# A fused macaron transformer block: no maxima by way of ACT and POOL, row loads two slots later

## The chip, the cores and the metric

One core of a Trainium2 chip runs the whole program. The metric is device time in microseconds, the median of several executions; the profile is of one of them. PE is TensorE, DVE VectorE, ACT ScalarE, POOL GpSimd, and SP the engine that issues most DMAs.

## The reference

For x of 4096 tokens by 256 features, in float32:

```
x = x + 0.5 * ffn(layernorm(x))
x = x + attention(layernorm(x))     # 16 heads of 16 features, causal, softmax
x = x + 0.5 * ffn(layernorm(x))
```

`ffn` expands to 1024 features, applies ten butterfly stages, GELU, ten more stages, and contracts to 256. Attention is

```
Q, K, V = x WQ, x WK, x WV          # per head, 16 wide
scores = Q K^T / 4, masked to the causal part
out = softmax(scores) V, then WO
```

## The kernel before

The butterflies are folded into two dense matrices at the start. Then eight tiles of 512 tokens pass through the first ffn and the Q, K, V projections (0 to 378 us), the attention loop follows (378 to 1723 us), and the second ffn with the output projection ends the program.

**The attention loop.** A head has 36 chunks: pairs of a query tile j and a key tile c <= j, 512 by 512, in the order j = 5, 4, 3, 2, 1, 0, 6, 7 and, for each j, c from j down to 0. A chunk has four units, so a head has 144 and the loop 2304. For unit u the kernel makes two things.

- The scores of 128 keys against 512 queries, transposed (keys on the partitions), in one of three PSUM banks (L1348). ACT takes the exponential (L774), POOL masks the diagonal blocks (L610), and PE multiplies by the values (L1364), some units later. The negated row maximum is no separate subtraction: it stands as two more rows in the query tile `QT`, against two rows of ones in `KT`, so the score comes out with the maximum taken off.
- The row maxima themselves, which therefore must be known before. They are computed 23 chunks (92 units) ahead: while PE does the scores of unit u, it does the plain product for the maximum of item u + 92 (128 queries against 512 keys, L1238) in one of four other banks, and DVE reduces it to one column of `MXP` (L1018; with a mask at L1014 for the items with j = c, which are 128 to 512 wide). A bank is free for item u + 4 when item u is reduced.

PE's program runs in groups of three units: score and maximum of each of the three, then the value products of three earlier units. A score waits for the exponential of the unit three before it.

**Copied maxima.** Of the items, those with index 1 modulo 12 in their head and j != c (109 in all) take another way. ACT copies the bank to SBUF (`copy_maxima`, L786), POOL folds the 512 columns to 256 with three instructions (subtract, relu, add: L622, L624, L626), and three groups later DVE reduces the 256 (`final_maximum`, L1083). The copies go to memory that the projection stage stages its stores from, so ACT waits once, ahead of the first copy, until those stores have landed.

**The negated maxima.** When all items of the first four row tiles (j = 5, 4, 3, 2) of a head are reduced, and again when those of the other four are, DVE negates the maximum over chunks, splits it into two parts and transposes them into `MT` (`split_step`, L965 to L974). SP's `load_m` waits for that and issues four DMAs of 4 KB (L474) that put the rows into `QT`. The first score of the head, and the first score with j = 1, wait for them (`m_ld`).

**SP's order.** SP runs through slots s, one for each chunk, from -23 on. At a slot it issues, in this order: `load_m(i)` for the i whose `split_slot(i)` is s - 1; if the maxima item chunk s + 23 has j = 7 or c = 0, a wait for that chunk's maxima products and the loads of the next head's K (two DMAs, L455 and L456) or Q (two DMAs, L462 and L463) for the maxima; if chunk s has j = 7 or c = 0, a wait for its scores and the same loads for the scores; then the stores of sums. It has no other order: what waits holds all behind it. For the first four row tiles of head h, `split_slot` is 36h - 5, so `load_m` stands ahead of slot 36h - 4; for the other four it is 36h + 13 and stands ahead of slot 36h + 14. Chunk 36h is the head's first.

Of the kernel before, what the change touches and what calls it, by code (L numbers as in the profile page):

```python
# [32 lines left out]
NT = S // TILE  # L33
NB = S // P
BT = TILE // P
# [19 lines left out]
NU = len(UNITS)  # L55
UNIT_N = H * NU
GROUP = 3
# [3 lines left out]
S_BANKS = 3  # L61
P_BUFFERS = 8
C_BUFFERS = 6
FOLD_WIDTHS = (256,)
FOLD_STEPS = 3 * len(FOLD_WIDTHS) - 1


# [8 lines left out]
MX0_FIRST = (BT - 1) * BT  # L76
LAST_LEFT = len(MX0[NT - 2]) - 4
SLICE = 2 * 16
COPIED = frozenset(m for m in range(NU) if m % 12 == 1)
WO_AT, XT_AT = (24, 25, 26, 28), 37  # L80
O_BUFFERS = 3
Q32 = 32
# [9 lines left out]
def place(j):  # L92

    return (j + 2) % NT
# [6 lines left out]
def program(nc, x, w_exp_t, up_w, outer, down_w, w_con, b_con, down_b, wq, wk, wv, wo, out):  # L101
    ctx = ExitStack()
    with ctx:
# [3 lines left out]
        def sem(name):  # L107
            return ctx.enter_context(nc.semaphore(name))
# [48 lines left out]
        def bank(b, n=512):  # L157
            return PS[:, b * 512:b * 512 + n]
# [80 lines left out]
        parts_out = [sem(f"parts_out{i}") for i in range(4)]  # L239
# [115 lines left out]
        def unit(u):  # L355

            h, i = divmod(u, NU)
            return h, i // BT, *UNITS[i]
# [4 lines left out]
        def ends_tile(u):  # L363

            _, _, _, c, k = unit(u)
            return c == 0 and k == BT - 1
# [13 lines left out]
        def max_item(u):  # L380

            return u + MX_AHEAD

        def copied(u):

            _, _, j, c, _ = unit(max_item(u))
            return u < MX_UNITS and j != c and max_item(u) % NU in COPIED

# [13 lines left out]
        def split_items(i):  # L402

            h, grp = divmod(i, 2)
            first, last = (LAST[ORDER[FIRST_ROWS - 1]] + 1) * BT if grp else 0, NU if grp else (
                LAST[ORDER[FIRST_ROWS - 1]] + 1) * BT
            return [h * NU + m - MX_AHEAD for m in range(first, last) if h * NU + m >= MX_AHEAD]

        def split_group(i):
            return split_items(i)[-1] // GROUP + 1  # L410
# [4 lines left out]
        def mx_bank(u):  # L415
            return MAX_BANKS[u % len(MAX_BANKS)]
# [16 lines left out]
        def _(sp):  # L433
# [81 lines left out]
                sp.wait_ge(parts_out[w], 16 * (NT + 1))  # L515

            def split_slot(i):
                return (split_group(i) + 2) * GROUP // BT - 2

            for s in range(-AHEAD, H * NCH + 3):  # L520

                for i in range(1, 2 * H):
                    if split_slot(i) == s - 1:
                        load_m(i)
                h, n = divmod(s + AHEAD, NCH)
                j, c = CH[n] if h < H - 1 else (0, 1)
                if j == NT - 1 or c == 0:
                    sp.wait_ge(mx_ps, max(h * NMX + BT * (n + 1), AHEAD * BT))
                    sp.sem_inc(passed[3], 1)
                    if j == NT - 1:  # L530
                        load_k(NK, h + 1, c, ld_nk[c])
                    if c == 0:
                        load_q(NQ, h + 1, j, ld_nq[j])

                h, n = divmod(s, NCH)
                j, c = CH[n] if 0 <= h < H - 1 else (0, 1)
                if j == NT - 1 or c == 0:
                    sp.wait_ge(st_ps, (h * NCH + n + 1) * BT)
                    sp.sem_inc(passed[3], 1)
                    if j == NT - 1:  # L540
                        load_k(CK, h + 1, c, ld_ck[c])
                    if c == 0:
                        load_q(CQ, h + 1, j, ld_cq[j])
                for h, j in tile_ended(s - 2):
                    store_sums(h, j)
                for h, j in tile_ended(s - 3):
                    if h == H - 1 and RANK[j] < 2:
                        load_sums(RANK[j])
# [15 lines left out]
        def _(pool):  # L564
# [39 lines left out]
            def mask(u):  # L604
                _, _, j, c, kb = unit(u)
                if j == c:
                    pool.wait_ge(exp_done, u + 1)
                    pool.sem_inc(passed[0], 1)
                    tri = PB[u % P_BUFFERS][:, kb * P:(kb + 1) * P]
                    nc.gpsimd.affine_select(out=tri, in_=tri, compare_op=ALU.is_ge, fill=0.0, base=0,  # L610
                                            pattern=[[1, P]], channel_multiplier=-1).then_inc(masked, 1)

            def fold(u):
# [4 lines left out]
                steps = FOLD_STEPS * n  # L618
                for k, w in enumerate(FOLD_WIDTHS):
                    done = steps + 3 * k  # L620
# [5 lines left out]
                    last = nc.gpsimd.tensor_tensor(c[:, 0:w], d, c[:, 0:w], ALU.add)  # L626
                    if w != FOLD_WIDTHS[-1]:
                        last.then_inc(fold_step, 1)
# [34 lines left out]
        def _(act):  # L663
# [67 lines left out]
            def take_v(t, blocks=range(BT)):  # L731
                for b in blocks:
                    act.wait_ge(v_ps, t * BT + b + 1)
                    nc.scalar.activation(V[:, t * BT + b, :, 0:DH],
                                         y_bank(b).rearrange("p (h v) -> p h v", v=DH), ACT.Copy
                                         ).then_inc(v_ev, 1)

            for t in range(NT + 1):
# [26 lines left out]
                if t and t != NT - 1:  # L765
                    take_v(t - 1)

            def exponential(u):
                _, _, j, c, k = unit(u)
                q0 = P * k if j == c else 0  # L770
                if u >= P_BUFFERS:
                    act.wait_ge(pv_done, u - P_BUFFERS + 1)
                act.wait_ge(st_ps, u + 1)
                nc.scalar.activation(PB[u % P_BUFFERS][:, q0:TILE], bank(u % S_BANKS)[:, q0:TILE],  # L774
                                     ACT.Exp, scale=1.0 / DH ** 0.5).then_inc(exp_done, 1)

            def copy_maxima(u):

                n = COPY_N[u]
                if n == 0:  # L780
                    for w in range(1, 4):
                        act.wait_ge(parts_out[w], 16 * (NT + 1))
                if n >= C_BUFFERS:
                    act.wait_ge(mx_red, RED_N[COPIES[n - C_BUFFERS]])
                act.wait_ge(mx_ps, max_item(u) + 1)
                nc.scalar.activation(COPY[n % C_BUFFERS], bank(mx_bank(u)), ACT.Copy).then_inc(mx_copied, 1)  # L786
# [9 lines left out]
            for g in range(GROUP_N):  # L796
                for u in group_units(g):
                    exponential(u)
                for u in items_in(g):
                    if copied(u):  # L800
                        copy_maxima(u)
                for u in VALUES_IN[g]:
                    if ends_tile(u):
                        take_sums(u)
# [11 lines left out]
        def _(dve):  # L816
# [262 lines left out]
            def final_maximum(u):  # L1079

                _, n, j, c, qs = unit(max_item(u))
                dve.wait_ge(mx_folded, COPY_N[u] + 1)
                nc.vector.tensor_reduce(MXP[:, BT * place(j) + qs, c:c + 1], COPY[COPY_N[u] % C_BUFFERS][:, 0:FOLD_WIDTHS[-1]],  # L1083
                                        AX.X, ALU.max).then_inc(mx_red, 1)
# [394 lines left out]
```

## Time and profile before

| | |
|---|---|
| median of 3 runs | 1938.48 us (1936.29 to 1940.48) |
| the profiled execution | 1940.48 us |
| its span, first to last instruction | 1938.7 us |
| mean granted TensorE clock | 0.993 |
| PE, DVE, ACT, POOL busy | 1888.6, 1633.7, 1420.4, 564.2 us |
| maxima reduced from PSUM, 512 wide / masked / by way of a copy | 1683 / 512 / 109 |

An engine's busy time is the union of its instructions, so a queue of overlapping instructions counts once. The end of a matmul is modelled, so a PE that shows as busy isn't PE at its peak. The difference of 1.8 us between the execution and its span lies outside the instructions.

### The profile page before, as it was taken

How to read it: one execution, taken by the hardware profiler on the slowest of the kernel's cores; microseconds unless marked ns; L12 is line 12 of the kernel's file. 1: busy time of each engine (PE TensorE's matmuls, PEld its weight loads, DVE VectorE, ACT ScalarE, POOL GpSimd, SP SyncE). 2: the span in 40 equal slices, each digit the busy share in tenths (PEclk: the TensorE clock that was granted, in tenths of full speed). 3: DMA queues.
4: the chain of work that ended last, by engine and by line, in shares of the span. 5: the costliest groups of instructions: out<-in, count | busy, mean ns of one | idle time of the engine just before them, and what ended most of it. 6: DMA issues, size and time to landing. Idle time of an engine off the chain costs nothing.

```text
span 1938.7 us, 62648 instructions
## 1 busy us (share of the span) xinstructions
PE 1888.6 (97%) x24312; PEld 1306.9 (67%) x24312; DVE 1633.7 (84%) x3630; ACT 1420.4 (73%) x2887; POOL 564.2 (29%) x1063
## 2 busy tenths in 40 slices
PE   4999999899999999999999999999999999999999
PEld 3777777666666666666666666666666666679998
DVE  7745566599999999999999999999999999746763
ACT  4412222389998999989899998999999899874443
POOL 3100000032332323232233323323233232225444
PEclk8999999999999999999999999999999999999999
DMA  7111112221121211112121221211112111102110
GB/s 201 48 57 52 52 59 78 71 56 43 43 55 43 51 47 46 46 42 55 42 50 44 47 50 43 52 45 50 42 42 56 42 51 35 55 26 66 66 44 23
DMA packets 82841, 102.43 MB, mean 53 GB/s; under 512 B 16753, under 2 KB 45169, under 8 KB 82545
## 3 DMA queue, kind: packets, MB, share of 16 engines
q1 hardware_dynamic: 81920, 98.03, 18.7%
q8 instruction: 193, 3.16, 0.7%
q14 instruction: 104, 0.84, 0.1%
q10 hardware_dynamic: 624, 0.40, 0.1%
HBM read 68.46 MB, written 29.36 MB: 50 GB/s over the span
## 4 chain that ended last, share of the span: by engine, by line
PE 91%; DVE 4%; DMA 2%; ACT 1%; SPq 1%; issue 1%; POOL 0%; POOLq 0%; ACTq 0%; DVEq 0%
PE PS L1364 31%; PE PS L1348 30%; PE PS L1238 9%; PE PS L1215 7%; PE PS L1185 6%; PE PS L1412 5%; PE PS L1293 1%; PE PS L1151 1%; DMA k_parts<-OA 1%; PE PS L1209 1%; DVE BNS L833 1%; DVE OA L886 1%; DMA PG<-w_exp_t 1%; ACT OA L685 0%; POOL QT L654 0%
## 5 line engine op out<-in xcount | busy, mean ns | idle before, releaser
L774 ACT ACTIVATE PG<-PS 128x512 f32<-128x512 f32 (+3 forms) x2304 | 1136.8, 565 | 110.7 <-PE PS L1348 78.6
L1018 DVE TENSOR_REDUCE MXP<-PS 128x1 f32<-128x512 f32 x1683 | 1040.0, 682 | 35.4 <-PE PS L1238 28.6
L1238 PE MATMUL PS<-KT,QT 48*128 48x512 f32 (+3 forms) x2304 | 770.7, 431 | 3.4 <-DVE MXP L1018 2.3
L1348 PE MATMUL PS<-QT,KT 50*128 50x512 f32 (+3 forms) x2304 | 736.2, 423 | 3.4 <-ACT PG L774 3.0
L1364 PE MATMUL PS<-PG,VH 128*17 128x128 f32 x16896 | 652.3, 275 | 0.1
L1364 PEld LDWEIGHTS PS<-PG,VH 128*17 128x17 f32 x16896 | 433.1, 97 | 197.6 <-issue 181.8
L1348 PEld LDWEIGHTS PS<-QT,KT 50*128 50x128 f32 x2304 | 361.9, 184 | 277.2 <-ACT PG L774 206.2
L1238 PEld LDWEIGHTS PS<-KT,QT 48*128 48x128 f32 x2304 | 365.1, 184 | 34.2 <-issue 14.3
L1014 DVE CUSTOM_DVE_ANT_0 PS<-PS,MASK 128x128 f32<-128x128 f32 (+3 forms) x512 | 242.4, 512 | 40.7 <-PE PS L1238 38.2
L610 POOL TENSOR_SCALAR_AFFINE_SELECT PG<-PG 128x128 f32<-128x128 f32 x512 | 144.9, 294 | 395.0 <-ACT PG L774 384.6
L703 ACT ACTIVATE PG<-PS,GB 128x512 f32<-128x512 f32 x128 | 90.4, 707 | 174.2 <-PE PS L1185 174.2
L622 POOL TENSOR_TENSOR OA<-OA 128x256 f32<-128x256 f32 x109 | 80.1, 735 | 298.2 <-ACT OA L786 298.2
L982 DVE TENSOR_TENSOR X<-PS,X 128x256 f32<-128x256 f32 x96 | 40.5, 423 | 136.8 <-PE PS L1215 91.2
L1215 PE MATMUL PS<-MD,PG 128*128 128x256 f32 x512 | 121.0, 387 | 2.2 <-DVE X L982 1.4
L589 POOL TENSOR_TENSOR X<-X,OB 128x1024 f32<-128x1024 f32 x16 | 38.3, 2394 | 283.6 <-DVE XN L886 257.1
L601 POOL COPY VH<-V 128x68 f32<-128x68 f32 x128 | 30.6, 242 | 273.9 <-PE PS L1364 192.9
L654 POOL TENSOR_TENSOR QT<-PG,KT 128x512 fp32r<-128x512 f32 x64 | 85.8, 1374 | 82.4 <-ACT PG L703 82.4
L1215 PEld LDWEIGHTS PS<-MD,PG 128*128 128x128 f32 x512 | 94.0, 190 | 21.3 <-issue 5.9
L1185 PE MATMUL PS<-XTH,MU 128*128 128x512 f32 x256 | 104.6, 408 | 3.5 <-DVE MUL L952 1.6
L1185 PE MATMUL PS<-XTH,MUL 128*128 128x512 f32 x256 | 101.0, 394 | 0.0
L1185 PE MATMUL PS<-XTL,MU 128*128 128x512 f32 x256 | 100.9, 394 | 0.0
L624 POOL TENSOR_SCALAR OA<-OA 128x256 f32<-128x256 f32 x109 | 92.3, 846 | 9.5
(115 smaller groups left out, 1536.2 us busy)
## 6 DMA issues: line engine op xcount, KB each, us to landing
QT<-q_parts SPq DMA_DIRECT2D x256, 64.0 KB
KT<-k_parts SPq DMA_DIRECT2D x256, 64.0 KB
q_parts<-OA SPq DMA_DIRECT2D x16, 512.0 KB, 2.8
QT<-q_parts SPq DMA_DIRECT2D x256, 32.0 KB
k_parts<-OA SPq DMA_DIRECT2D x16, 512.0 KB, 5.4
KT<-k_parts SPq DMA_DIRECT2D x256, 32.0 KB
o_parts<-OS SPq DMA_DIRECT2D x128, 64.0 KB
OA<-o_parts SPq DMA_DIRECT2D x32, 256.0 KB
```

Of the source, the lines that this page charges most:

```text
L610: nc.gpsimd.affine_select(out=tri, in_=tri, compare_op=ALU.is_ge, fill=0.0, base=0, pattern=[[1, P]], channel_multiplier=-1).then_inc(mask ...
L624: nc.gpsimd.tensor_scalar(d, d, 0.0, None, ALU.max).then_inc(fold_step, 1)
L703: nc.scalar.activation(G[:, b, :], src, ACT.Gelu, bias=GB[:, b:b + 1]).then_inc(gelu_done, 1)
L774: nc.scalar.activation(PB[u % P_BUFFERS][:, q0:TILE], bank(u % S_BANKS)[:, q0:TILE], ACT.Exp, scale=1.0 / DH ** 0.5).then_inc(exp_done, 1)
L1014: nc.vector.tensor_tensor_reduce(out=s, in0=s, in1=MASK[:, 3 * P - qs * P:3 * P - qs * P + w], scale=1.0, scalar=-3e38, op0=ALU.add, op1=A ...
L1018: nc.vector.tensor_reduce(dst, bank(b), AX.X, ALU.max).then_inc(mx_red, 1)
L1185: last = mm(dst, w[:, k, b * P:(b + 1) * P].bitcast(f32r), x[:, k, :].bitcast(f32r), start=(k == 0 and x is XTH and w is MU), stop=(k == D ...
L1215: last = mm(y_bank(b, y), lhs[:, k, b * P:(b + 1) * P], rhs[:, k, :], start=(k == 0), stop=(k == nk - 1))
L1238: mm(bank(4 + qs % 2 if b is None else b, w), q[0:SC, (BT * place(j) + qs) * P:(BT * place(j) + qs + 1) * P].bitcast(f32r), k[0:SC, c * TI ...
L1348: mm(bank(u % S_BANKS)[:, q0:TILE], kt[0:SM, kb * P:(kb + 1) * P].bitcast(f32r), qt[0:SM, place(j) * TILE + q0:(place(j) + 1) * TILE].bitc ...
L1364: last = mm(O_SUM[qs * Q32:qs * Q32 + DV, :], VH[:, c * BT + kb, :], PB[u % P_BUFFERS][:, qs * P:(qs + 1) * P], start=(j == c and kb == 0) ...
L1412: last = mm(y_bank(b, y), g[:, i, cols].bitcast(f32r), w[:, i, :].bitcast(f32r), start=(i == 0 and w is MDH and g is GH), stop=(i == HB - ...
```

## The change

`COPIED` becomes empty, so no maximum goes by ACT and POOL. `FOLD_WIDTHS` gets a second entry. `split_slot` is two larger, so both row loads of a head stand two slots later in SP's program. ACT's wait for the stores moves from the first copy to a place ahead of the first exponential.

```diff
-FOLD_WIDTHS = (256,)
+FOLD_WIDTHS = (256, 128)
 FOLD_STEPS = 3 * len(FOLD_WIDTHS) - 1
...
-COPIED = frozenset(m for m in range(NU) if m % 12 == 1)
+COPIED = frozenset(())
...
             def split_slot(i):
-                return (split_group(i) + 2) * GROUP // BT - 2
+                return (split_group(i) + 2) * GROUP // BT
...
                 if t and t != NT - 1:
                     take_v(t - 1)
 
+            for w in range(1, 4):
+                act.wait_ge(parts_out[w], 16 * (NT + 1))
+
             def exponential(u):
...
                 n = COPY_N[u]
-                if n == 0:
-                    for w in range(1, 4):
-                        act.wait_ge(parts_out[w], 16 * (NT + 1))
                 if n >= C_BUFFERS:
```

## Rows read from the trace of the kernel before

**Rows 1.** Table of stretches, one head: PE, PEld, DVE, ACT, POOL busy; clock; DMA.
```profile
885.70:969.30 83.60, 83.60 (x1348) 53.36 (x1344) 81.53 (x185) 76.14 (x160) 27.05 (x61) 1.00 0.19 47
```

**Rows 2.** Groups by line and shape, DVE: count, busy, mean ns, idle before, releaser.
```profile
L1018 DVE TENSOR_REDUCE MXP<-PS 128x1 f32<-128x512 f32 x1683 | 1040.0, 682 | 35.4 <-PE PS L1238 28.6
...
L1083 DVE TENSOR_REDUCE MXP<-OA 128x1 f32<-128x256 f32 x109 | 44.6, 409 | 0.0
```

**Rows 3.** Waits from 467.4 to 1638.4, fourteen heads: total us, times, longest.
```profile
PEld PS L1348 <- ACT PG L774: 177.8, 831, 0.3
...
DVE PS L1014 <- PE PS L1238: 16.4, 56, 0.4
...
PEld PS L1238 <- DVE MXP L1018: 5.2, 28, 0.2
```

**Rows 4.** Timeline of DVE in a head: start, us, instruction, [idle before <-releaser].
```profile
877.31 0.69 DVE L1018 TENSOR_REDUCE MXP<-PS 128x1 f32<-128x512 f32 x1
877.91 0.17 DVE L972 TENSOR_TENSOR MP<-NEGM,MP 128x16 fp32r<-128x16 f32 x1
...
884.09 6.27 DVE L1018 TENSOR_REDUCE MXP<-PS 128x1 f32<-128x512 f32 x10
...
898.54 0.43 DVE L1014 CUSTOM_DVE_ANT_0 PS<-PS,MASK 128x256 f32<-128x256 f32 x1 [0.28 <-PE PS L1238]
...
900.38 6.84 DVE L1018 TENSOR_REDUCE MXP<-PS 128x1 f32<-128x512 f32 x11
907.15 0.41 DVE L1083 TENSOR_REDUCE MXP<-OA 128x1 f32<-128x256 f32 x1
907.47 3.79 DVE L1018 TENSOR_REDUCE MXP<-PS 128x1 f32<-128x512 f32 x6
```

**Rows 5.** Timeline of all engines at the start of head 0.
```profile
375.87 0.60 SPq L474 DMA_DIRECT2D QT<-MT  x1
...
377.92 0.49 PE L1348 MATMUL PS<-QT,KT 50*128 50x512 f32 x1
...
378.45 1.43 ACT L774 ACTIVATE PG<-PS 128x512 f32<-128x512 f32 x4
...
384.89 0.60 ACT L786 ACTIVATE OA<-PS 128x512 f32<-128x512 f32 x1 [3.74 <-DMA k_parts<-OA]
...
386.03 0.79 PE L1348 MATMUL PS<-QT,KT 50*128 50x512 f32 x1 [3.05 <-ACT PG L774]
...
392.13 0.50 PE L1348 MATMUL PS<-QT,KT 50*128 50x512 f32 x1
```

**Rows 6.** Timeline of PE around the start of head 6, and inside it.
```profile
873.48 0.50 PE L1238 MATMUL PS<-KT,QT 48*128 48x512 f32 x1
...
880.57 0.50 PE L1238 MATMUL PS<-KT,QT 48*128 48x512 f32 x1
...
885.67 0.49 PE L1348 MATMUL PS<-QT,KT 50*128 50x512 f32 x1
...
927.62 0.50 PE L1348 MATMUL PS<-QT,KT 50*128 50x512 f32 x1
```

**Rows 7.** Table of stretches, columns as in rows 1: a projection tile's gap, head 0's start.
```profile
280.00:283.00 3.00, 1.61 (x12) 1.25 (x11) 1.67 (x6) 0.69 (x1) 0.00 (x0) 1.00 0.00 0
...
386.00:392.00 6.00, 5.97 (x60) 3.35 (x60) 4.10 (x7) 4.07 (x8) 1.89 (x3) 0.50 0.31 74
```

**Rows 8.** Timeline of SP's DMA issues around the start of head 6, and inside it.
```profile
874.10 0.62 SPq L462 DMA_DIRECT2D QT<-q_parts  x1
...
878.82 2.64 SPq L474 DMA_DIRECT2D QT<-MT  x4
...
884.01 0.60 SPq L462 DMA_DIRECT2D QT<-q_parts  x1
...
886.35 0.60 SPq L455 DMA_DIRECT2D KT<-k_parts  x1
...
920.52 2.64 SPq L474 DMA_DIRECT2D QT<-MT  x4
```

## The prediction, made before the changed kernel ran

> **What bounds the kernel now.** I read the table of stretches first [rows 1]. The attention loop fills the span from 378 to 1723 us, and one of its sixteen heads lasts 83.6 us, again and again. In it PE shows as busy all the time, DVE for 81.5 us, ACT for 76.1 and POOL for 27. A busy PE is modelled, so the table alone doesn't say whether PE or DVE sets the pace.
>
> The list by shape [rows 2] says what DVE does: 512-wide reductions straight from PSUM, and 109 reductions of 256 folded columns. The waits inside 14 whole heads [rows 3] are all short: PE waits 178 us for the exponentials, never over 0.3 us at a time, which is the turn from one group to the next; it waits 5.2 us for DVE to free a bank, and DVE waits 16.4 us for PE ahead of the short masked reductions. Nobody waits for a DMA. So PE and DVE hold each other in turn through four PSUM banks.
>
> The timeline of DVE [rows 4] gives prices. A reduction shows as 0.69 us but the next instruction starts 0.60 us later (877.31 to 877.91), so in a queue it costs 0.60. The folded one costs 0.32 (907.15 to 907.47). Eleven 512-wide reductions and one folded one, so twelve units with one copy among them, take from 900.38 to 907.47: 7.09 us, or 1.77 for a group of three. Without a copy DVE wants 3 x 0.60 = 1.80 for three units, and PE does the three groups of 880.57 to 885.67 in 1.70 each [rows 6]; those have masked items, where DVE is quick. DVE is thus the tighter engine on unmasked items and PE on masked ones, and the copies stand among the former.
>
> **The change, part by part.**
>
> *The copies go.* 109 items lose an ACT copy of 0.60 us and three POOL instructions, and DVE reduces 512 columns where it reduced 256. POOL is busy a third of a head, so its part is worth nothing. With `COPIED` empty no fold runs, and the second width in `FOLD_WIDTHS` is dead text, worth zero. DVE's extra is 109 x (0.60 - 0.32) = 30 us, some 2.0 per head. The Trainium skill (VectorE: DVE Perf Modes, "The TRN2 errata — SBUF-src ops pay a fixed extra latency per instruction") prices a PSUM source at 120 cycles plus the width and an SBUF source at 58 plus the width, at 0.96 GHz. By that the difference would be 0.33 us an item and the extra 36 us, an estimate; the trace's starts say 0.28.
>
> How much of the 30 shows? Where twelve units with a copy take 7.09 us, twelve reductions take 7.20: 0.11 more, not 0.28, since the copy left DVE short of work just behind it. Where masked items follow, DVE waits 0.28 at one place (898.54 [rows 4]), which swallows one whole difference. Of the seven copies in a head I count three of the first kind (0.3 us) and four of the second (about 0); ACT, freed of 7 x 0.60 us, may give back 0.1. I take +0.2 us per head, 3 us in all. The bounds: all 30 us, if nothing is hidden; and a gain, if DVE's whole idle time in a head goes (83.6 - 81.5 = 2.1), and with it the 0.08 that each reduction from an empty pipe costs more (five such waits a head in rows 3, up to fifteen with the shorter ones, 1.2 us): 81.5 - 1.2 + 2.0 = 82.3 against 83.6, so -1.3 per head.
>
> *ACT's wait moves ahead of the first exponential.* Before, it stands ahead of the first copy. ACT had made six exponentials by then, waited 3.74 us for a store and went on at 384.89 [rows 5]. After, the first exponential, which ran at 378.45, can't start before 384.89. PE has three banks for scores, so it stops after three units where it now gets through nine. It restarts at about 385.5, when the first exponential of 0.60 us is done, instead of 386.03, and two groups behind. The clock was at 0.50 between 386 and 392 [rows 7], and two groups took 392.13 - 386.03 = 6.1 us [rows 5]. I take the clock to rise at the same 392; then two groups are left to do at full clock, 2 x 1.7 less the 0.5 of the earlier restart: +2.8 us, once. Bounds: 0.6 (one exponential, if the rest is caught up) and 6.1 (both at half clock).
>
> *The row loads move two slots back.* I think this is the part that decides. `load_m` brings the negated row maxima into the query tile, and the first score of a head waits for it. By the formula the loads for the first four row tiles of head h stand in SP's program ahead of slot 36h - 4 before, and ahead of slot 36h - 2 after. SP is one queue. Moved past slots -4 and -3 (counted from the head's start), they stand behind slot -3's waits, for the maxima of chunk 20 of the next head and the scores of chunk -3, and behind its four K and Q loads. The last of those maxima is that of unit -9, a 512-wide masked one, at 880.57 for 0.50 us; the head starts at 885.67 [rows 6]. Then:
> - the maximum ends at 881.07; SP wakes 0.12 later (a maximum that ended at 873.98 let it issue at 874.10, rows 6 and 8 together, the same kind of wait): 881.19;
> - the four loads of slot -3: 884.01 to 886.35 for the same four in the kernel before [rows 8], 2.34 us: 883.53;
> - four small loads of maxima, 2.64 us together [rows 8], the last 0.61 of them, so it starts 2.03 on: 885.56;
> - its landing. No view gives it for these loads. Above: ahead of head 0 the last was issued at 375.87 and the first score ran at 377.92, so 2.05 us or less [rows 5]. Below: the 0.6 of the issue itself. I take 1.8, near the only row that shows one: 887.36.
>
> The need is at 885.67, so PE stands 1.7 us at the start of each head. Before, the same loads were issued from 878.82 on, the last at 880.85, and landed by 882.9, with 2.8 us to spare; nothing hides them now. Queued behind PE's wait are the head's scores and its maxima, so DVE is next. It holds four unmasked reductions from 884.09 [rows 4] and is done at 886.5. The first new maximum ends at 887.36 + 0.50, so DVE stands for 1.4 us, and as it is the tighter engine in the eighteen unmasked units that follow, that is what the head loses. Bounds: 0.2 (a landing in 0.6) and 1.9 (all of PE's, with a landing of 2.05). Fifteen heads (1 to 15) make 21 us, 3 to 29.
>
> The loads for the other four row tiles also move two slots, past slot 14, whose scores are done by then and whose two loads take 1.2 us, part of which SP stood idle. They started at 920.52, would start at about 920.8, land by 924.9, and are needed at 927.62 [rows 6, 8]: nothing, with 2.7 us of cover; each microsecond later than that would cost one per head. The K and Q loads that stood behind the row loads come earlier, not later.
>
> The sum: 3 + 2.8 + 21 = 27 us. The profiled execution took 1940.48 us (span 1938.7), 2 us above the median of the three, 1938.48. So 1967 for it, 1965.5 by the median; I give 1966.
>
> **The rivals.**
>
> *The row loads are in time.* Then SP would have to reach them 1.7 us sooner, or PE the head's start 1.7 later. For it: DVE lags more without the copies and may push the head's start back. Against it: the wait for unit -9 is program order, and the same three groups, masked ones, lie between it and the head in either kernel. It leaves 3 + 2.8: 1944, between 1940 and 1949, part of it no measurable change.
>
> *Faster.* The row loads are in time and the copies' own disturbance was the larger cost: ACT's 0.60 us copy delays exponentials, which PE waits for at 831 turns [rows 3], and DVE's idle time goes. The floor is -1.3 x 15 + 2.8 = -17 us, so 1921; halfway between it and no gain per head it is 1932. It decides once the loads land by 885.67 and more than 0.2 us per head of DVE's waits vanish beyond the added work. Against it: the waits behind masked items come from PE, which has no less to do.
>
> *DVE pays in full as well.* 21 + 2.8 + 30: 1992. For it: DVE is busy for 81.5 of 83.6 us. Against it: the 7.09 us above.
>
> *PE's clock falls at each head's start.* The clock was at 0.50 for six microseconds after PE had stood 3.05 us ahead of 386.03, but is 1.00 in a stretch of 3 us at a projection tile's start, of which PE is busy 1.61 [rows 5, 7]. If 1.7 us were enough, two groups would take 6.1 us and not 3.4, so 2.7 more per head, 40 us: 2006. The Trainium skill (TensorE: Matmul & The Clock Gate, "What's actually happening") has the gate drop to 1.2 GHz when the array has been idle and lift it when it has been busy. By that rule a stall in every head could cost this much; the trace agrees on both levels, 0.50 and 1.00, and rows 7 speak for a gap this short passing.
>
> **How the numbers follow.** Row loads late, as in the sum (1955 to 1976): 0.63. DVE in full as well: 0.08. Clock: 0.06. Loads in time: 0.17, of it 0.05 within 0.2% and 0.12 slower. Faster: 0.06. 0.2% (3.9 us) is about what a measurement of this kernel can tell from no change. So faster 0.06, same 0.05, slower 0.89. The range leaves out the clock case, the faster one and the lower part of "in time", 1943 to 1992; the likeliest case's own is 1955 to 1976.
>
> **What the changed profile would show.** PE waiting ahead of the scores' line for a DMA of `MT`, 15 times, 1 to 2 us each; DVE idle for 1.4 us just after; heads of 85.2 us, not 83.6; 109 more 512-wide reductions; SP's four small loads behind two pairs of K and Q loads and starting 2 us before the head; ACT's first exponential at about 384.9. I am wrong if heads last 83.6 with no such wait, if they last 88 with a clock below 1.00, or if DVE shows no gap in a head that still grows by 3 us.

## The result: 3.85% slower, and the profile after

The changed kernel takes 2011.9 us (2010.7 to 2019.8, 4 runs) against 1939.2 in the same comparison: a ratio of 1.0385, interval 1.0356 to 1.0414. The forecast was 1966 and its range ended at 1992. The profiled execution took 2005.3 us, 64.8 more than the one shown of before.

The waits of the changed kernel have a row that before had nowhere (us in total, times, longest):

```profile
PE PS L1348 <- DMA QT<-MT: 34.8, 15, 2.9
```

That is the forecast wait, at all fifteen heads, but 2.3 us each and not 1.7. At the start of head 5, SP's timeline, against [rows 8]:

```profile
816.52 0.60 SPq L462 DMA_DIRECT2D QT<-q_parts  x1
...
818.34 0.41 SPq L456 DMA_DIRECT2D KT<-k_parts  x1
818.79 2.64 SPq L474 DMA_DIRECT2D QT<-MT  x4
821.55 0.62 SPq L455 DMA_DIRECT2D KT<-k_parts  x1
```

and PE's, against [rows 6]:

```profile
820.23 0.85 PE L1364 MATMUL PS<-PG,VH 128*17 128x128 f32 x24
823.70 0.46 PE L1348 MATMUL PS<-QT,KT 50*128 50x512 f32 x1 [2.62 <-DMA QT<-MT]
...
825.39 0.79 PE L1238 MATMUL PS<-KT,QT 48*128 48x512 f32 x1
...
828.38 0.79 PE L1348 MATMUL PS<-QT,KT 50*128 50x512 f32 x1
...
831.35 0.79 PE L1348 MATMUL PS<-QT,KT 50*128 50x512 f32 x1
```

and DVE's, against [rows 4]:

```profile
819.42 2.48 DVE L1018 TENSOR_REDUCE MXP<-PS 128x1 f32<-128x512 f32 x4
824.24 3.86 DVE L1018 TENSOR_REDUCE MXP<-PS 128x1 f32<-128x512 f32 x6 [2.35 <-PE PS L1238]
829.24 1.89 DVE L1018 TENSOR_REDUCE MXP<-PS 128x1 f32<-128x512 f32 x3 [1.14 <-PE PS L1238]
```

Read them together. The four small loads start at 818.79, behind the Q and K loads of slot -3. PE would have gone on at about 821.0 and goes on at 823.70. The last load was issued 2.03 after the first, at 820.82, so it took nearly 2.9 us to release PE. DVE works off its four reductions and stands for 2.35. What follows is new: from 825.4 on a 512-column product shows 0.79 us and not 0.50, and three units take 2.97 (828.38 to 831.35) and not 1.7. PE's granted clock has fallen from 1.00 to 0.50 of full speed ("half clock" below), and now DVE stands again, 1.14 us, behind a slow PE.

The table of stretches, whole heads of the changed kernel (columns as in [rows 1]):

```profile
468.90:559.40 90.50, 88.01 (x1344) 55.29 (x1345) 83.19 (x184) 73.24 (x152) 10.89 (x40) 0.94 0.17 43
...
737.20:823.70 86.50, 83.85 (x1344) 53.58 (x1345) 82.80 (x184) 73.20 (x152) 10.90 (x40) 1.00 0.18 46
...
1089.10:1175.30 86.20, 83.88 (x1344) 53.53 (x1344) 82.79 (x184) 73.19 (x152) 10.88 (x40) 1.00 0.18 46
1175.30:1264.30 89.00, 86.61 (x1346) 54.77 (x1346) 83.04 (x184) 73.23 (x152) 10.91 (x40) 0.96 0.16 44
```

In eleven of heads 1 to 14 the clock is below 1.00, in heads 4, 8 and 14 it isn't. The last two rows each hold one stall of about 2.36 us (at their ends) and differ in the clock. The windows are rounded to 0.1 us; from first score to first score these heads last 86.23 and 88.93 us, so 2.7 apart. Take the stall from a head at full clock and 83.9 is left, against 83.65 before.

That gives the account of the 64.8 us: PE stands for 34.8; fifteen heads are 0.23 longer otherwise, 3.5; head 0, without the stall at its end, took 92.3 against 89.5 in the trace of before, 2.8; the loop began 3.5 earlier than in the profile of before (its start lay between 374.4 and 378.3 in all the traces of this study, whatever the edit). What is left, 64.8 - 34.8 - 3.5 - 2.8 + 3.5 = 27.2, is the half clock; summed head by head (length less the stall in it less 83.87) it is 27.4.

Two smaller expectations came in. ACT's first exponential stands behind the store, and runs 6.7 us after the loop's first score (at 374.40), where 7.0 was forecast:

```profile
381.12 1.43 ACT L777 ACTIVATE PG<-PS 128x512 f32<-128x512 f32 x4 [6.23 <-DMA k_parts<-OA]
```

and the group of 512-wide reductions has the 109 more, against [rows 2]:

```profile
L1018 DVE TENSOR_REDUCE MXP<-PS 128x1 f32<-128x512 f32 x1792 | 1091.8, 678 | 80.8 <-PE PS L1238 80.4
```

### The profile page after: what moved, and what is told of

Read it like the earlier page. It is cut to its first block, busy times and chain, and to the rows that moved or that the text cites. A ratio compares the mean times of both kernels' runs of the same rounds, so it can differ in the third digit from the quotient of the medians.

```text
span 2003.5 us, 62109 instructions
## 1 busy us (share of the span) xinstructions
PE 1915.5 (96%) x24312; PEld 1316.7 (66%) x24312; DVE 1654.8 (83%) x3630; ACT 1374.5 (69%) x2778; POOL 313.0 (16%) x736
## 4 chain that ended last, share of the span: by engine, by line
PE 86%; DVE 4%; SPq 4%; DMA 3%; issue 1%; ACT 1%; POOL 0%; POOLq 0%; ACTq 0%; DVEq 0%
PE PS L1364 29%; PE PS L1348 28%; PE PS L1238 9%; PE PS L1215 7%; PE PS L1185 6%; PE PS L1412 4%; DMA QT<-MT 2%; SPq L474 2%; PE PS L1293 1%; PE PS L1151 1%; PE PS L1209 1%; DVE BNS L833 1%; DVE OA L886 1%; SPq L462 1%; DMA PG<-w_exp_t 1%
## 5 line engine op out<-in xcount | busy, mean ns | idle before, releaser
L1018 DVE TENSOR_REDUCE MXP<-PS 128x1 f32<-128x512 f32 x1792 | 1091.8, 678 | 80.8 <-PE PS L1238 80.4
L1238 PE MATMUL PS<-KT,QT 48*128 48x512 f32 (+3 forms) x2304 | 783.4, 439 | 2.9 <-DVE MXP L1018 2.3
L1348 PE MATMUL PS<-QT,KT 50*128 50x512 f32 (+3 forms) x2304 | 745.3, 430 | 41.3 <-DMA QT<-MT 34.8
L1364 PE MATMUL PS<-PG,VH 128*17 128x128 f32 x16896 | 666.1, 279 | 0.0
L1364 PEld LDWEIGHTS PS<-PG,VH 128*17 128x17 f32 x16896 | 438.7, 98 | 213.9 <-issue 190.8
L1348 PEld LDWEIGHTS PS<-QT,KT 50*128 50x128 f32 x2304 | 369.0, 189 | 316.0 <-ACT PG L777 197.7
L1238 PEld LDWEIGHTS PS<-KT,QT 48*128 48x128 f32 x2304 | 373.9, 189 | 34.5 <-issue 14.6
L1412 PE MATMUL PS<-W,KT 128*128 128x256 f32 x256 | 74.0, 289 | 0.6 <-POOL QT L654 0.6
L1412 PE MATMUL PS<-W,QT 128*128 128x256 f32 x256 | 72.1, 282 | 0.0
```

The costliest lines, as they stand in the source:

```text
L1018: nc.vector.tensor_reduce(dst, bank(b), AX.X, ALU.max).then_inc(mx_red, 1)
L1238: mm(bank(4 + qs % 2 if b is None else b, w), q[0:SC, (BT * place(j) + qs) * P:(BT * place(j) + qs + 1) * P].bitcast(f32r), k[0:SC, c * TI ...
L1348: mm(bank(u % S_BANKS)[:, q0:TILE], kt[0:SM, kb * P:(kb + 1) * P].bitcast(f32r), qt[0:SM, place(j) * TILE + q0:(place(j) + 1) * TILE].bitc ...
L1364: last = mm(O_SUM[qs * Q32:qs * Q32 + DV, :], VH[:, c * BT + kb, :], PB[u % P_BUFFERS][:, qs * P:(qs + 1) * P], start=(j == c and kb == 0) ...
L1412: last = mm(y_bank(b, y), g[:, i, cols].bitcast(f32r), w[:, i, :].bitcast(f32r), start=(i == 0 and w is MDH and g is GH), stop=(i == HB - ...
```

## The experiments

Theory A: the late row loads cost what PE stands, and nearly as much again by the half clock that follows. Theory B, the rival: DVE sets the pace, pays in full for the missing copies, and a stall or a slow PE costs only what DVE can't make up.

### The row loads put back

```diff
 # in the changed kernel
-                return (split_group(i) + 2) * GROUP // BT
+                return (split_group(i) + 2) * GROUP // BT - 2
```

> The changed kernel with the row loads back at their old place in SP's order; the copies stay away and ACT's wait stays early. Theory A (the late row loads, and the half clock that follows each stall, make nearly the whole loss): the fifteen waits for MT and all half-clock stretches inside heads go, heads fall from 88.2 to about 83.9 us, and the time is 1939 + 3.5 (0.23 per head for the missing copies) + 2.8 (ACT's wait) = 1945, between 1942 and 1949. Theory B (the missing copies cost DVE their full 30 us and the stalls only what DVE stands): heads of 85.6 us, 1939 + 30 + 2.8 = 1972.

Measured: 1948.2 us (1945.0 to 1949.7), ratio 1.0050 (1.0035 to 1.0065). No wait for `MT` is left, and the heads last 84.10 on average (here and below by their first scores; the windows shown are rounded):

```profile
806.40:890.40 84.00, 84.00 (x1348) 53.95 (x1344) 82.67 (x185) 73.13 (x153) 10.91 (x40) 1.00 0.20 46
```

So the row loads carry 64 of the 73 us. Theory B, at 1972, is out. But each head is 0.45 longer than before, not 0.23: the missing copies cost 6.8 us where no stall hides a part of them. Head 0 took 93.45, 4.0 more than before; half clock lasted 13.7 us there, and 10.2 in the changed kernel.

### The row loads alone

```diff
 # in the kernel before
-                return (split_group(i) + 2) * GROUP // BT - 2
+                return (split_group(i) + 2) * GROUP // BT
```

> The kernel before with its copies and its ACT wait, only the row loads two slots later. Theory A: PE stands 2.3 us at 15 head starts (35 us) and the clock falls after most of them (0.4 us lost per us at half clock, about 73 us of it in the changed kernel: 29 us): 1939 + 64 = 2003, between 1990 and 2010, with a mean clock of about 0.975. Theory B: only DVE's standing time counts, 15 x 1.4 = 21 and a little for the longer stall: 1960 to 1970, although the clock falls as well.

Measured: 2008.3 us (1993.0 to 2013.6), ratio 1.0349 (1.0302 to 1.0396). Theory A gave 2003. The waits (the list puts 14 of the fifteen down to the loads), and one head at full clock beside the one before it:

```profile
PE PS L1348 <- DMA QT<-MT: 34.0, 14, 3.8
```

```profile
1273.50:1360.20 86.70, 83.62 (x1346) 53.27 (x1346) 81.67 (x184) 76.14 (x159) 26.96 (x61) 1.00 0.18 46
1183.10:1273.50 90.40, 88.04 (x1346) 55.14 (x1346) 81.94 (x184) 76.14 (x159) 26.92 (x61) 0.94 0.17 44
```

The first has a stall of 3.08 us in it and is 3.0 longer than a head of before (86.68 against 83.65): nothing of the stall is made up. The spread of 20 us between runs is wider than for any other kernel here, and goes with the mean granted clock: 1993.0 us at 0.982, 2003.2 at 0.976, 2013.6 at 0.972.

### PE kept busy while it waits

Ten products of 512 columns ahead of the wait, into the bank that the score then overwrites:

```diff
+                if h and k == 0 and n == 0:
+                    pe.wait_ge(exp_done, u - S_BANKS + 1)
+                    for _ in range(10):
+                        mm(bank(u % S_BANKS), CK[0:SC, c * TILE:c * TILE + P].bitcast(f32r),
+                           CQ[0:SC, place(j) * TILE:(place(j) + 1) * TILE].bitcast(f32r), start=True, stop=True)
                 for g in range(2):
                     if k == 0 and c == j and j == ORDER[g * FIRST_ROWS]:
                         pe.wait_ge(m_ld[g], (h + 1) * 16 * BT)
```

> The changed kernel, with ten 512-column products ahead of PE's wait for the row loads at the start of heads 1 to 15; their result is overwritten by the score. They leave nothing out and add 10 x 0.22 us of PE work inside the time in which PE stands. Theory A (the clock falls because PE stands, and that costs about 30 us on top of the stalls): the clock stays at 1.00 in all heads, the heads last 83.9 + 2.3 = 86.2 us instead of 88.2, and the time falls to 2012 - 30 = 1982, between 1975 and 1990. Theory B (DVE sets the pace, so a slower PE costs nothing): the clock stays up, the time stays within 5 us of 2012.

Measured: 1990.3 us (1986.4 to 1993.6), ratio 1.0263 (1.0245 to 1.0280). PE's timeline at a head's start, and the head:

```profile
818.41 2.35 PE L1338 MATMUL PS<-QT,KT 48*128 48x512 f32 x9
...
820.83 0.39 PE L1353 MATMUL PS<-QT,KT 50*128 50x512 f32 x1
```

```profile
820.80:907.00 86.20, 86.20 (x1356) 55.94 (x1355) 82.84 (x184) 73.00 (x152) 10.91 (x40) 1.00 0.17 45
```

More work on PE, 22 us less time. The score comes 4.6 us after the first small load was issued, against 4.9 at the same head of the changed kernel, so it is nearly as late (in some heads it now waits for the ten products and not for the load). Yet the products behind it run at 0.39 and the head lasts the 86.2 that were forecast. Theory B's 2012 is out. Theory A's 1982 was missed as well, and its range just so: the clock was to stay at 1.00 in all heads, and in four (1, 2, 10 and 13) it fell for 6.8 to 10.2 us. In five heads the ten products ran out before the load had landed and PE stood again, for 0.1 to 0.5 us; these four are among them, and in the fifth (head 11, 0.33 us) the clock held. Half clock in the heads behind a stall fell from 72 us to 31. At 0.4 us for each that is an estimate of 16 us saved, where the medians say 22 and the profiled executions 12. The direction is settled, the size only roughly.

### The missing copies alone

```diff
 # in the kernel before
-COPIED = frozenset(m for m in range(NU) if m % 12 == 1)
+COPIED = frozenset(())
```

> The kernel before with COPIED empty and nothing else; without a copy ACT never waits for the stores. With both other parts undone the changed kernel's heads were 84.10 us against 83.65. Theory A (the copies hid part of DVE's work, and the wait at head 0 with the half clock after it is a separate cost): heads of 84.10, head 0 falls from 89.5 to about 84.5 since neither ACT nor PE stands at 385, so 1938.5 + 15 x 0.45 - 5 = 1940, between 1938 and 1943. Theory B (head 0's slow start comes from the first products of the loop themselves, not from ACT's wait): head 0 stays at 89 and the time is 1945.

Measured: 1939.7 us (1936.8 to 1941.7, 11 runs), ratio 1.0007 (0.9999 to 1.0016): no change that can be measured. It is two changes of opposite sign. Head 0 and one of the others:

```profile
378.10:462.00 83.90, 83.62 (x1323) 53.42 (x1322) 81.95 (x184) 72.73 (x152) 11.83 (x46) 1.00 0.24 64
806.00:890.00 84.00, 84.00 (x1348) 53.97 (x1345) 82.66 (x185) 73.11 (x153) 10.90 (x40) 1.00 0.19 46
```

Each later head is 0.44 longer, and head 0 loses 5.6 (89.47 to 83.89), since with no copy there is no wait for the stores, PE doesn't stand, and the clock stays at 1.00. Theory A gave 1940.

### ACT's wait alone

```diff
 # in the kernel before
+            for w in range(1, 4):
+                act.wait_ge(parts_out[w], 16 * (NT + 1))
+
             def exponential(u):
...
-                if n == 0:
-                    for w in range(1, 4):
-                        act.wait_ge(parts_out[w], 16 * (NT + 1))
```

> The kernel before with ACT's wait for the stores ahead of the first exponential, copies and row loads as before. Theory A: one cost at the start, +2.8 to +4.0 us as head 0 showed in the run with the row loads put back (93.45 against 89.47): 1941.5 to 1942.5, all in head 0, and other heads stay at 83.65. Theory B: what head 0 loses is made up in heads 1 and 2, since DVE and PE hold each other: within 1 us of before.

Measured: 1941.3 us (1940.1 to 1943.9, 11 runs), ratio 1.0015 (1.0006 to 1.0024). Head 0, and the next:

```profile
374.80:467.00 92.20, 86.15 (x1321) 53.77 (x1320) 80.92 (x184) 75.47 (x159) 27.96 (x67) 0.94 0.24 58
467.00:550.70 83.70, 83.70 (x1350) 53.46 (x1346) 81.62 (x185) 76.24 (x161) 26.93 (x61) 1.00 0.20 47
```

+2.8 us in head 0 and nothing made up: theory A (its range began at 1941.5), and the term of the prediction.

### One slot later, not two

```diff
 # in the changed kernel
-                return (split_group(i) + 2) * GROUP // BT
+                return (split_group(i) + 2) * GROUP // BT - 1
```

> The changed kernel with the row loads one slot later than before, not two. By the prediction's reckoning they start when slot -4's four loads are issued, about 5.1 us ahead of the head, and land 1.3 us (with a landing of 1.8 us) to 0.2 us (with 2.9) ahead of it. Theory A: no wait for MT, clock 1.00 in heads, as with the row loads put back: 1948, between 1944 and 1951. Theory B (each slot of delay costs its share): half of the loss is there, 1975 to 1985.

Measured: 1946.4 us (1945.5 to 1951.8), ratio 1.0048 (1.0035 to 1.0062): as with the loads put back. The second slot alone makes the loss. The first slot uses up nearly all the room: in this trace the loads land 0.25 to 0.9 us ahead of the score in heads 1 to 14, and PE stood for 0.5 us at one head, where theory A had no wait.

### At the same slot, ahead of its loads

```diff
 # in the changed kernel; load_m ahead of the slot only for odd i and for head 15
                     sp.wait_ge(mx_ps, max(h * NMX + BT * (n + 1), AHEAD * BT))
                     sp.sem_inc(passed[3], 1)
+                    for i in range(2, 2 * H - 2, 2):
+                        if split_slot(i) == s:
+                            load_m(i)
```

> The changed kernel, with the row loads of heads 1 to 14 at the same slot -3, behind its wait for the maxima but ahead of its four K and Q loads (for head 15, which has no such loads, they stay as in the changed kernel). They would start about 4.5 us ahead of the head, the last 2.5 ahead, and land 0.7 ahead with 1.8 us of landing, 0.4 us late with 2.9. Theory A (it is the issue of the four loads ahead, 2.3 us, that makes the row loads late, and the wait itself leaves just enough time): no or short waits for MT (under 0.4 us), clock 1.00 in heads: 1948 to 1955. Theory B (the wait for the maxima alone makes them late): 1990 or more.

Measured: 1949.5 us (1948.5 to 1950.5), ratio 1.0061 (1.0046 to 1.0076). One wait of 1.5 us is left, at head 15, where the loads weren't moved:

```profile
PE PS L1351 <- DMA QT<-MT: 1.7, 2, 1.5
```

```profile
1052.09 0.41 SPq L456 DMA_DIRECT2D KT<-k_parts  x1
1053.41 2.62 SPq L474 DMA_DIRECT2D QT<-MT  x4
1056.07 0.62 SPq L462 DMA_DIRECT2D QT<-q_parts  x1
```

So the wait for the maxima does not make the row loads late by itself; the four loads ahead of them do, by their issue and by more. The updates of the loads' semaphore in the traces tell when the last small load has landed, counted from its issue:

| run | K and Q loads ahead end | landing, us (mean) |
|---|---|---|
| before | 0.7 us ahead of the first small load | 1.8 in every head |
| this run, heads 1 to 14 | 0.9 us ahead | 1.8 to 2.5 (2.0) |
| changed kernel | directly ahead | 1.9 to 2.9 (2.4) |
| one slot later, heads 1 to 14 | directly ahead | 2.4 to 3.4 (2.7) |

In these runs PE's score follows the landing by 0.25 us where it waits for it. The Trainium skill (DMA: Bandwidth & Descriptors, "Queues, rings and completion order") says that SP has one ring on each of the DMA engines and that descriptors are taken from it in ring order. The traces agree in part: the small loads land later directly behind loads of 32 and 64 KB, but with the same loads ahead the landing varies by 1 us from head to head. What holds them was not tested.

### Behind one pair

```diff
 # in the changed kernel; load_m ahead of the slot only for odd i
                     sp.wait_ge(st_ps, (h * NCH + n + 1) * BT)
                     sp.sem_inc(passed[3], 1)
+                    for i in range(2, 2 * H, 2):
+                        if split_slot(i) == s:
+                            load_m(i)
```

> The changed kernel, with the row loads of heads 1 to 15 at slot -3 behind the two Q loads and ahead of the two K loads, so 1.15 us earlier than in the changed kernel. Its stall was 2.3 us there, so it is 1.1 to 1.2 us here. Theory A: PE's standing is 15 x 1.15 = 17 us, and whether the clock falls at a stall this short is open: 1965 if it does not, up to 1990 if it falls as often as at 2.3 us; I expect it to fall in few heads, 1965 to 1975. Theory B (a stall costs about the same whatever its length, because the clock falls at each): 1990 to 1995.

Measured: 1964.1 us (1960.9 to 1966.2), ratio 1.0131 (1.0114 to 1.0148). Its waits, and two heads with stalls of about 1.2 and 1.4 us:

```profile
PE PS L1351 <- DMA QT<-MT: 15.1, 12, 2.7
```

```profile
645.30:730.40 85.10, 83.94 (x1344) 53.58 (x1344) 82.87 (x184) 73.20 (x152) 10.88 (x40) 1.00 0.17 45
1070.00:1155.00 85.00, 83.60 (x1344) 53.21 (x1341) 82.82 (x184) 73.20 (x152) 10.87 (x40) 1.00 0.20 47
```

PE stands 17 us over the fifteen heads (the list puts twelve of the waits down to the loads), half of the changed kernel's, and the time is 16 us above the kernel without stalls, not 32. In fourteen of the fifteen the stall is between 0.3 and 1.5 us and the clock stays at 1.00; the one stall of 2.73 us, in front of head 2, is followed by ten microseconds of half clock. Theory B, a like cost whatever the length, is out.

### A version faster than both

The loop's first copy is what makes ACT wait in the kernel before [rows 5]. Left to DVE:

```diff
 # in the kernel before, in copied(u)
-            return u < MX_UNITS and j != c and max_item(u) % NU in COPIED
+            return 12 <= u < MX_UNITS and j != c and max_item(u) % NU in COPIED
```

> The kernel before, with the copy of the loop's first twelve units (unit 5) left to DVE, so ACT's first copy and its wait for the stores come at unit 17. Theory A (at unit 5 ACT waits 3.7 us for the stores, PE stands for 3.05 us and then runs at half clock for 6.8 us, all of it because of this one copy): head 0 falls from 89.5 to 84 or 85 us and the time to 1933.5, between 1932 and 1936, faster than either kernel. Theory B (the clock falls there anyway, from what PE did before the loop): it stays within 1 us of 1938.5.

Measured: 1932.3 us (1931.3 to 1934.7, 7 runs), ratio 0.9970 (0.9959 to 0.9981). Head 0, whose clock is to be held against the 0.50 in [rows 7], and ACT's first copy, against the 3.74 us of waiting in [rows 5]:

```profile
375.70:459.30 83.60, 83.35 (x1321) 53.15 (x1320) 80.95 (x184) 75.17 (x158) 25.60 (x64) 1.00 0.24 64
```

```profile
386.24 0.62 ACT L786 ACTIVATE OA<-PS 128x512 f32<-128x512 f32 x1
```

No wait stands ahead of the copy, the clock holds, and head 0 falls from 89.5 to 83.6. The gain is 0.3% of the time, small but outside the noise.

## Why the prediction was wrong, by its own steps

- **What sets the pace.** PE and DVE hold each other, and the runs agree with DVE being the tighter one by a little once the copies are gone: of a stall of 2.3 us without copies all but 0.2 reach the end of the head (83.87 + stall, against 84.10 without one), and with copies all of the 3.1 us did, in the one such head at full clock. The forecast had let 1.4 of 1.7 through.
- **The copies**, +0.2 us per head: too small, 0.45 by themselves (84.10 against 83.65), 6.8 us. The seven differences of 0.28 make 2.0, so most of it was hidden, as said. It does not come copy by copy: by the starts of the score products in the two traces, a head without copies falls 0.16 us behind in its first 24 units and 0.33 in units 48 to 60, and makes up 0.21 in units 96 to 108. Why there is open. That POOL's and ACT's relief is worth little held.
- **ACT's wait**, +2.8: measured 2.8 alone. In the runs that also lack the copies head 0 had between 2.8 and 4.1 more, so the term is good to a microsecond or so.
- **The row loads.** The mechanism, the place, the count and SP's part were as forecast: the reckoning put the first small load 2.1 us before the head would start, and it was issued 2.2 before. The failed step is the landing, "I take 1.8": it was 1.9 to 2.9, 2.4 on average, directly behind four larger loads, and PE went on 0.25 later still. In the kernel before 1.8 was right for the landing alone, and the 0.25 was left out: at head 0 the two make the 2.05. So that bound was no upper bound for loads that stand directly behind four others. With 2.3 us of stall per head the term is 34.8, or 31 if the 0.2 per head that DVE makes up is taken off here and the copies stand at their full 6.8, not 21.
- **The clock.** The step that failed most. It stood among the rivals at 0.06, with a price of 2.7 us per head; that price is what the half clock costs in a head with 6.8 us of it (2.7 between the last two rows of heads above), and with 27 us it is the largest thing left out of the sum. What spoke against it was one stretch with a gap of 1.4 us, for a stall reckoned at 1.7 and in truth 2.3. The same trace of the kernel before held a nearer case, in the last tile ahead of the loop, which the prediction doesn't weigh: PE stood for 2.28 us, and the granted clock was 0.50 from 364.9 to 371.7 us:

```profile
365.30 1.39 PE L1238 MATMUL PS<-KT,QT 48*128 48x512 f32 x2 [2.28 <-DVE MXP L1018]
```

```profile
363.00:371.00 8.00, 5.72 (x14) 4.04 (x13) 5.64 (x12) 0.83 (x2) 0.00 (x0) 0.62 0.00 0
```

- **The clock, in all of that trace.** From 50 us on PE's gaps of 0.85 to 1.46 us left the clock at 1.00, and the two of 2.28 and 3.05 were followed by 0.50. The Trainium skill (TensorE: Matmul & The Clock Gate, "HAM oscillation — how this bites in real kernels") describes a kernel that waits for a DMA in each round of its loop and starts every round at the low clock. The traces agree in eleven of fourteen heads; in the other three the clock held.
- **The sum**, by the profiled executions: copies, net of what DVE makes up, 3.5 (forecast 3), ACT 2.8 (2.8), stalls 34.8 (21), clock 27 (0), an early start of the loop -3.5.
- Of the signs listed in the prediction, the fifteen waits, the 109 reductions, the order of SP's loads and ACT's late first exponential showed. The waits were 1.0 to 2.9 us and not 1 to 2, DVE stood for 1.6 to 2.8 us in heads 1 to 14 and not for 1.4, and the heads were not 85.2. "88 with a clock below 1.00" was named as what would prove it wrong, and came: 88.15 on average.

What stays open: why the clock falls at one stall and not at another of the same length. In the changed kernel it fell after 2.18 us and not after 2.37; with the row loads alone it fell after 1.87 and not after 2.33; with the ten products it fell in four of the five heads in which PE stood for 0.1 to 0.5 us behind them. Why the small loads land later is open as well. The account of the 64.8 us is that of the profiled execution. The other runs of the changed kernel are some 6 us longer, and the clock doesn't explain all of it: one of them, 2010.7 us, has the same mean clock of 0.976.

## What to carry to other kernels

When a queue's entry is moved, walk it to where its consumer waits and add up every issue ahead of it, then take its landing from a place where the same traffic stands in front of it; a small load directly behind large ones landed up to 1.1 us later here. And a stall of TensorE can cost twice: price it once as standing time and once as slow time after, since here 35 us of standing brought 27 us of half clock, and halving the stall removed nearly all of the second. Before calling a stall too short for that, look through the whole trace for the gap nearest to it in length, and at the clock behind it. A wait that stands in front of rare work (one copy in the loop's first units) can cost nearly all that the work saves: here 5.6 us at head 0 against 6.6 in the other fifteen heads, had back by skipping one copy.

## What the hardware showed that was not expected

- Filling the wait with needless products made the kernel 22 us faster (2011.9 to 1990.3).
- Stalls of 0.3 to 1.5 us left the granted clock at 1.00 in all fourteen cases of one run; of the fourteen stalls between 1.9 and 2.9 us in the changed kernel eleven were followed by 3.4 to 10.2 us at 0.50. Length alone doesn't decide: behind the ten needless products, 0.1 to 0.5 us of standing were followed by 0.50 in four cases of five.
- In a loop in which DVE is busy for 81.5 of 83.6 us, a stall of PE is hardly absorbed: with copies none of 3.1 us was in the one head at full clock, without them 0.2 of 2.3.
